# Mixture-of-experts kernel: layout and number of the gate scratch copies, place of the gate work and of the w1 low halves

**Profile.** How to read it: one execution, slowest core, us unless ns; L and a number is a source line. 1 busy time by engine, 2 the same in 40 slices (tenths; PEclk the granted TensorE clock), 3 DMA queues, 4 the chain that set the end, 5 groups by cost and what they waited for, 6 DMA issues and landing times.

```text
span 131.2 us, 1767 instructions
## 1 busy us (share of the span) xinstructions
PE 111.9 (85%) x572; PEld 86.5 (66%) x572; DVE 74.7 (57%) x186; ACT 62.9 (48%) x142; POOL 60.9 (46%) x71
## 2 busy tenths in 40 slices
PE   6899999789999999999998999200499999999960
PEld 2578779687799799998996787000275676767410
DVE  0113482998389985999499876300005657566630
ACT  4144705869546756664565747100043565565210
POOL 3014445310496977594779920000893365565200
PEclk9965555799999999999999999965558999999998
DMA  1898940005649200669716999629994100000003
GB/s 48 223 230 266 291 124 0 0 8 144 159 126 165 48 5 5 148 123 175 145 61 125 133 149 145 137 79 144 130 153 131 34 10 0 0 0 0 0 0 80
DMA packets 14860, 12.94 MB, mean 99 GB/s; under 512 B 1058, under 2 KB 14756, under 8 KB 14820
## 3 DMA queue, kind: packets, MB, share of 16 engines
q1 hardware_dynamic: 14848, 12.84, 47.0%
q10 hardware_dynamic: 4, 0.00, 0.0%
HBM read 12.25 MB, written 0.59 MB: 98 GB/s over the span
## 4 chain that ended last, share of the span: by engine, by line
PE 61%; DMA 14%; DVE 10%; SPq 8%; issue 2%; POOL 1%; ACT 1%; POOLq 0%; ACTq 0%
PE psB L829 13%; PE psA L829 13%; PE psR L851 12%; DMA gate_rows<-gT 9%; SPq L339 5%; DMA gate_cols<-gate_rows 5%; PE psY L851 5%; PE psR L780 3%; PE psA L809 3%; SPq L333 3%; PE psR L772 2%; DVE lin L698 2%; PE psM L787 2%; PE psX L761 2%; DVE act L722 1%
## 5 line engine op out<-in xcount | busy, mean ns | idle before, releaser
L425 POOL TENSOR_TENSOR actg<-act,gate_cols 128x512 f32<-128x512 f32 x31 | 39.3, 1279 | 35.1 <-DMA gate_cols<-gate_rows 24.0
L698 DVE TENSOR_SCALAR lin<-psB,one_b1b 128x256 f32<-128x256 f32 (+1 forms) x48 | 25.9, 567 | 36.1 <-PE psB L829 36.1
L515 ACT ACTIVATE psA<-psA,lim_b1a 128x256 f32<-128x256 f32 (+1 forms) x48 | 24.6, 518 | 42.6 <-PE psA L829 42.6
L851 PE MATMUL psR<-actg,w_sb 128*128 128x512 f32 x32 | 17.6, 653 | 10.8 <-POOL actg L425 10.8
L829 PE MATMUL psA<-xn_hi,w_hi 128*128 128x256 f32 (+1 forms) x48 | 23.5, 490 | 0.7 <-DVE act L722 0.7
L722 DVE SCALAR_TENSOR_TENSOR act<-lin,psA 128x512 f32<-128x512 f32 x32 | 21.9, 684 | 1.1 <-DVE lin L698 0.4
L521 ACT ACTIVATE psA<-psA,limit_col 128x512 f32<-128x512 f32 x32 | 21.2, 662 | 1.0
L851 PE MATMUL psY<-actg,w_sb 128*128 128x256 f32 x64 | 17.3, 393 | 0.0
L829 PE MATMUL psB<-xn_hi,w_hi 128*128 128x256 f32 (+1 forms) x48 | 17.2, 358 | 0.0
L851 PEld LDWEIGHTS psR<-actg,w_sb 128*128 128x128 f32 x32 | 6.5, 206 | 14.6 <-POOL actg L425 11.6
L829 PE MATMUL psA<-xn_lo,w_hi 128*128 128x256 f32 (+1 forms) x48 | 16.0, 334 | 0.0
(11 more groups left out here) (94 smaller groups left out, 136.4 us busy)
## 6 DMA issues: line engine op xcount, KB each, us to landing
gate_cols<-gate_rows SPq DMA_DIRECT2D x16, 512.0 KB, 10.4
w_sb<-in_L_ffn_w SPq DMA_DIRECT2D x4, 512.0 KB, 8.2
w_sb<-in_L_ffn_w SPq DMA_DIRECT2D x4, 256.0 KB, 8.1
x_sb<-in_x SPq DMA_DIRECT2D x1, 256.0 KB, 5.4
out<-y_sb SPq DMA_DIRECT2D x8, 32.0 KB, 5.1
out<-y_sb SPq DMA_DIRECT2D x4, 64.0 KB, 1.8
x_sb<-in_x SPq DMA_DIRECT2D x1, 192.0 KB, 2.7
x_sb<-in_x SPq DMA_DIRECT2D x1, 64.0 KB, 2.0
```

The source lines that it names most:

```text
L425: nc.gpsimd.tensor_tensor(actg[:, u % SUM_DEPTH, w].rearrange("p (r n) -> p r n", r=r), act[:, u % ACT_DEPTH, w].rearrange("p (r n) -> p r ...
L515: last = nc.scalar.activation(psA[u % 2][:, o], psA[u % 2][:, o], ACT.Relu, scale=-1.0, bias=lim_b1a[:, e0 + k:e0 + k + 1])
L698: last = nc.vector.tensor_scalar(lin[:, v % 2, o], psB[v % 2][:, o], one_b1b[:, e0 + k:e0 + k + 1], LIMIT + 1.0, ALU.add, ALU.min)
L851: last = nc.tensor.matmul(bank[:, 0:n], w2_sb[:, e0 + k, :], actg[:, u % SUM_DEPTH, part(c, k)], start=False, stop=(e0 + k == E - 1))
```

**Timings so far.**

- time, median of 3 runs: 134.24 us
- the profiled execution: its time, its span: 133.0 us, 131.2 us
- busy PE (matmuls): 111.9 us, 85%
- busy DVE (VectorE): 74.7 us, 57%
- busy ACT (ScalarE): 62.9 us, 48%
- busy POOL (GpSimd): 60.9 us, 46%
- granted TensorE clock, mean: 0.88
- chain that ended last: PE, DMA, DVE, SyncE queue: 61%, 14%, 10%, 8%

**Computes.**

```python
xw = jnp.einsum('ntd,dh->nth', x, Wx) + b                 # N=T=32, D=H=128
hs: next_h = tanh(xw_t + prev_h @ Wh)                     # 32 steps, h0 = cond
xn = hs * rsqrt(mean(hs * hs) + 1e-5) * norm_scale
logits = xn @ wg + bg                                     # 1024 x 16
vals, idx = top_k(logits, 4); gates = softmax(vals)
gate_full = einsum('tke,tk->te', one_hot(idx, 16), gates)
h = einsum('th,ehd->etd', xn, w1) + b1                    # 16 experts, 128 -> 256
a = minimum(h[..., ::2], 7.0); b = clip(h[..., 1::2], -7.0, 7.0)
s = a * sigmoid(1.702 * a) * (b + 1.0)
y = einsum('eti,eih->eth', s, w2) + b2
out = x + hs + einsum('eth,te->th', y, gate_full)         # float32 throughout
```

**Patch.** The scratch is laid out as [copy, pair, expert, token], so that the experts of one pair lie in one run; the write puts four copies, and each quarter of the partitions reads its own, experts 0 to 3 (runs of 4 KB) and 4 to 15 (12 KB) apart: eight DMAs a pair. `gate_cols` has the pair's place ahead of the expert. The gates of pairs 1 to 3 are summed, inverted and scaled in one unit, one earlier than before (6, 10, 14), and transposed in 7, 11 and 15, ahead of the down product; ScalarE copies them behind that unit's activations. Pair 3 is spread ahead of the stores of chunk 0. VectorE's low halves of w1 for pairs of experts 3 to 7 go to GpSimd, which does both halves of them before its loop.

```diff
-    W1_AHEAD, W1_LOW_AHEAD = 5, 3
+    W1_AHEAD, W1_SHARED = 5, 3
...
-    GATES, GATES_T = [[k] + [v + 3 + k for v in STATS[1:]] for k in (0, 1)]
+    GATES, GATES_T = [[k] + [v + 2 + k for v in STATS[1:]] for k in (0, 1)]
...
-    GATE_GROUPS = 4
-    EQ = E // GATE_GROUPS
+    GATE_GROUPS = [(0, 4), (4, E)]
+    COPIES = 4
+    PC = P // COPIES
...
-        gate_rows = nc.dram_tensor("gate_rows", [E, NT * P], F32)
-        gate_cols = sb("gate_cols", [P, E, 3 * 2 * P])
+        gate_rows = nc.dram_tensor("gate_rows", [COPIES, NQ, E, PW], F32)
+        gate_cols = sb("gate_cols", [P, 3, E, PW])
...
-                for k in range(e0 // EQ, (e0 + r - 1) // EQ + 1):
-                    eng.wait_ge(cols_loaded[q][k], 16)
+                for k, (e_from, e_to) in enumerate(GATE_GROUPS):
+                    if e_from < e0 + r and e0 < e_to:
+                        eng.wait_ge(cols_loaded[q][k], 16 * COPIES)
...
-                sp.dma_start(gate_rows[:, qc], gT[:, qc]).then_inc(rows_written, 16)
+                sp.dma_start(gate_rows[:, q, :, :].rearrange("c e t -> e c t"),
+                             gT[:, qc].rearrange("e (o t) -> e o t", o=1).to_broadcast([E, COPIES, PW])
+                             ).then_inc(rows_written, 16)
...
-                for k in range(GATE_GROUPS):
-                    es = slice(k * EQ, (k + 1) * EQ)
-                    sp.dma_start(gate_cols[:, es, gate_slice(q)],
-                                 gate_rows[es, qc].partition_broadcast(P)).then_inc(cols_loaded[q][k], 16)
+                for k, (e_from, e_to) in enumerate(GATE_GROUPS):
+                    for c in range(COPIES):
+                        sp.dma_start(gate_cols[c * PC:(c + 1) * PC, GATE_HALF[q], e_from:e_to, :],
+                                     gate_rows[c, q, e_from:e_to, :].partition_broadcast(PC)
+                                     ).then_inc(cols_loaded[q][k], 16)
...
-            for q in range(3):
+            for q in range(NQ):
                 spread_gates(q)
             sp.wait_ge(x_read, psX_turn(("out", 0)))
             store_rows(0)
-            spread_gates(3)
...
@@ GpSimd
+            for p in range(W1_SHARED, NP):
+                for a in range(2):
+                    w1_low(p, a)
             for v in range(NU - 1 + POOL_LAG):
...
-                if v + W1_LOW_AHEAD < NP:
-                    w1_low(v + W1_LOW_AHEAD)
...
@@ ScalarE
-                for q in at(GATES_T, u - 1):
-                    copy_gates(q)
...
                 for t in steps_at(u, 1):
                     tanh(t)
+                for q in at(GATES_T, u):
+                    copy_gates(q)
...
@@ VectorE
-                for q in at(GATES, v):
-                    gates_sum(q)
                 for q in at(RSTD, v):
                     route_top(q)
                 for q in at(RSTD, v - 1):
                     route_hot(q)
-                for q in at(GATES, v):
-                    gates_inverse(q)
...
-                if v + W1_LOW_AHEAD < NP:
-                    w1_low(v + W1_LOW_AHEAD)
                 for q in at(RSTD, v):
                     route_index(q)
                 for q in at(GATES, v):
+                    gates_sum(q)
+                    gates_inverse(q)
                     gates_scale(q)
...
@@ TensorE
-                        pe.wait_ge(w1_ready, (e0 + r - 1) // 2 + 1)
+                        pe.wait_ge(w1_ready if v < W1_SHARED else w1_half_ready, w1_low_count(v, 0))
...
                 for t in steps_at(v, 1):
                     step(t)
+                for q in at(GATES_T, v):
+                    transpose_gates(q)
                 if v >= LAG:
                     down(v - LAG)
                 for q in at(RSTD, v):
                     lay_rstd(pair_group(q))
-                for q in at(GATES_T, v):
-                    transpose_gates(q)
```

More of the change, by code:

```diff
@@ L178, in adaln_rnn_moe_kernel @@
         rows_written = sem("rows_written")
-        cols_loaded = [[sem(f"cols_loaded{q}_{k}") for k in range(GATE_GROUPS)] for q in range(NQ)]
+        cols_loaded = [[sem(f"cols_loaded{q}_{k}") for k in range(len(GATE_GROUPS))] for q in range(NQ)]
         x_mm = sem("x_mm")
@@ L249, in y_bank, with by_pair @@
             return psR if c == NC - 1 else psY
-        def gate_slice(q):
-            k = GATE_HALF[q]
-            return slice(k * PW, (k + 1) * PW)
         def gate_block(u, o):
             c, e0, r = unit(u)
-            k = GATE_HALF[first_pair(c)] * PW
-            n = CHUNKS[c] * P
+            k = GATE_HALF[first_pair(c)]
             if r > 1:
-                return gate_cols[:, e0:e0 + r, k:k + n]
-            return gate_cols[:, e0, k + o.start:k + o.stop]
+                return gate_cols[:, k, e0:e0 + r, :]
+            return gate_cols[:, k + o.start // PW:k + o.stop // PW, e0, :]
+        def by_pair(t):
+            return t.rearrange("p (r n) -> p r n", n=PW)
         def gates_here(eng, u):
@@ L267, in gates_here, with w1_low_count @@
             for q in range(first_pair(c), first_pair(c + 1)):
-                for k in range(e0 // EQ, (e0 + r - 1) // EQ + 1):
-                    eng.wait_ge(cols_loaded[q][k], 16)
+                for k, (e_from, e_to) in enumerate(GATE_GROUPS):
+                    if e_from < e0 + r and e0 < e_to:
+                        eng.wait_ge(cols_loaded[q][k], 16 * COPIES)
+        def w1_low_count(p, a):
+            return p + 1 if p < W1_SHARED else 2 * p - W1_SHARED + a + 1
         def steps_at(u, slot):
@@ L401, in xn_low, with w1_low @@
                                         xn_hi[:, group_cols(g)].bitcast(F32), ALU.subtract).then_inc(xn_ready, 1)
-            def w1_low(p):
-                pool.wait_ge(w1_hi_ready, 2 * p + 2)
+            def w1_low(p, a):
+                pool.wait_ge(w1_hi_ready, 2 * p + a + 1)
                 pe_ = slice(2 * p, 2 * p + 2)
-                nc.gpsimd.tensor_tensor(w1_lo[:, pe_, 1, :], w1_sb[:, pe_, 1::2], w1_hi[:, pe_, 1, :].bitcast(F32),
+                nc.gpsimd.tensor_tensor(w1_lo[:, pe_, a, :], w1_sb[:, pe_, a::2], w1_hi[:, pe_, a, :].bitcast(F32),
                                         ALU.subtract).then_inc(w1_half_ready, 1)
@@ L423, in gate_product @@
                 w = slice(0, width(u))
[L424 to L430, removed]
+                nc.gpsimd.tensor_tensor(by_pair(actg[:, u % SUM_DEPTH, w]), by_pair(act[:, u % ACT_DEPTH, w]),
+                                        gate_block(u, w), ALU.mult).then_inc(actg_done, 1)
+            w1_low(0, 1)
             power_rstd(0)
-            w1_low(1)
+            w1_low(1, 1)
             power_rstd(1)
-            w1_low(2)
+            w1_low(2, 1)
             power_expo(0)
             place_expo(0)
+            for p in range(W1_SHARED, NP):
+                for a in range(2):
+                    w1_low(p, a)
             for v in range(NU - 1 + POOL_LAG):
@@ L738, in _ @@
             for o in pieces(u):
-                nc.vector.tensor_tensor(actg[:, u % SUM_DEPTH, o], act[:, u % ACT_DEPTH, o], gate_block(u, o),
+                nc.vector.tensor_tensor(by_pair(actg[:, u % SUM_DEPTH, o]), by_pair(act[:, u % ACT_DEPTH, o]), gate_block(u, o),
                                         ALU.mult).then_inc(actg_tail, 1)
@@ L935, in _ @@
                     if c == 0:
-                        pe.wait_ge(w1_half_ready, (e0 + r - 1) // 2 + 1)
+                        pe.wait_ge(w1_half_ready, w1_low_count(v, 1))
                     up(v, 1, psB[v % 2], b_mm)
```

**Estimate beforehand.** PE was taken to set the pace nearly everywhere except at the turn to the last chunk. 134.24 - 10.8 (stop) - 3.2 (slow clock after it) = 120.2 us, taken as 120.5, range 118.0 to 124.5.

**After the run.** Change in run time: -6.6%.

The changed kernel takes 125.61 us in the median of 4 runs (before, beside them: 134.54); the ratio is 0.934 with an interval of 0.926 to 0.943. It is faster, by 8.9 us, where 14 were forecast. Chips differ by a per cent or two, so what follows compares by ratio to the kernel before on the same chip; ratios leave out executions that took over 1.5% longer than the fastest of their kernel.

A forecast was written before the change was run, and what follows sets the result against it.

The forecast's parts named there:

- The stop and what follows it: Turn to last chunk: TensorE's 10.8 us wait for the first gate product goes, plus 3.2 us of slow clock after it.
- The reason given for the stop: SyncE queue issues four stores from 71.96 us for 6.63 us, so pair 3's scratch write starts only at 78.64.
- the queue's earlier traffic: Pair 3's scratch write: its 7.4 us to landing includes this traffic; 3 to 5 us taken after the change.
- Gates made one unit earlier, near 71.3 us: Last pair's gates, with their spread ahead of the stores: the scratch write then starts about 7 us earlier.
- a few tenths: Gates summed within one unit: VectorE may be held this long (us) for GpSimd's product of hot and exponentials; so 120.5.
- First four experts there at 79 to 81 us: Last pair's spread: write 3 to 5 us, first four experts 4 to 5, ahead of PE's stop at 82.7 us.
- The w1 low halves on GpSimd: Moving them changes little: GpSimd idles before its first product at 34.6 us; VectorE loses five operations of 0.42 us.
- The way to a slower kernel: Copies into 32 partitions at half rate: 13 us spreads become 26, last gates near 100 us, 142 us; chance of slower 0.03.

**Why the prediction was wrong.**

**What the measured outcome came from.** The kernel is faster because the gate scratch and its copy in SBUF are laid out so that a pair's experts form one run, 4 and 12 KB in place of 1 KB; the runs' length and their distance in the scratch changed together. That alone, on the kernel before, with one copy, measured a ratio of 0.915 (120.1 us; the kernel before beside it 131.9). The spreads of 2 MB then went at up to 423 GB/s in the best slice of 40 where none had passed 175, and the stop of TensorE ahead of the last chunk, 10.8 us, was gone. The gain would have been larger without another part: with the gates of pairs 1 to 3 put back one unit and all else of the change kept, the ratio is 0.903 (120.8 us), against 0.934 for the whole change (125.6). So the early gates cost 3 per cent, about 4 us, and 8.9 us were gained where 14 were forecast.

**The stop and what follows it go, 10.8 and 3.2 us: right in size.** From the opening of the last chunk's sum to the end of the span the kernel took 49.6 us before and 35.8 after, 13.8 less, where 14.0 were summed. The two terms hold one by one: from that opening to the first down product were 11.9 us and are 1.05, 10.9 less; from the first down product to the end were 37.7 us and are 34.8, 2.9 less. That second part was read from 8.49 busy us at 0.62 of full clock, 92 to 102 us, and the matmuls bear it out: those of 512 columns started 0.43 us apart from 95.8 to 97.9 us, and 0.23 apart at the same place of the changed kernel. The changed kernel's table by stretches has full clock and no gap ahead of that place:

```profile
78.50:88.00 9.50, 9.50 (x42) 7.39 (x40) 6.51 (x10) 5.74 (x9) 6.42 (x6) 1.00 0.87 208
```

**The reason given for the stop: wrong, and the right size was luck.** The prediction put the stop to the SyncE queue, which issues four stores for 6.63 us ahead of pair 3's write. With the spread moved ahead of those stores and nothing else changed the kernel took 0.994 of the time; the write was issued at 75.00 us and landed at 85.76 (before, 78.64 and 86.01). What held the write was the spread of the pair before it, still moving at some 130 GB/s, and the same traffic stretched the issue of the stores: with the new layout alone, in the old order, they took 1.84 us, the stop was 0.8 us and the ratio 0.916. The prediction had noted the queue's earlier traffic and the longer runs, but as a side term of the write's landing, not as the cause. The time came out right on this point because the change contains the true cause as well.

Where it bears on this: the Trainium skill, "DMA: Bandwidth & Descriptors", Rules for kernel authors, says to use transfers of 128 partitions and at least 1 MiB, and that two transfers to disjoint halves of the partitions are not worth the bother. The runs agree, for quarters: one copy read by all 128 partitions in two transfers (0.5 and 1.5 MB) measured 0.915, four quarters in eight transfers 0.916, and the highest slice was 423 GB/s against 278 in the changed kernel's. The same page, Specifications, gives 512 B as the least transfer for full rate. The weight loads agree: the slice in which most packets held 512 B moved 291 GB/s. The spreads do not: with runs of 1 KB no slice passed 175 GB/s, so for this pattern the measurement decides, and 1 KB was not enough.

**Gates made one unit earlier, near 71.3 us, for "a few tenths" of hold: this step failed, and it is the miss.** The prediction moved them ahead by the length of a unit, from 73.9 us, and took nothing off for TensorE, which asks for the gates a unit earlier too; the few tenths stood for VectorE's wait for GpSimd. In fact TensorE, which works in program order, stood 1.9, 1.6 and 2.5 us ahead of its three later gate transposes, 6.0 us in all. The way to the opening of the last chunk's sum grew by 5.8 us: these 6.0, and 0.4 for a gate product, less 0.7 of waits that went. VectorE is the reason, from the timeline of the changed kernel for unit 14 (start, us, what):

```profile
71.28 0.87 DVE L703 TENSOR_SCALAR lin<-psB,one_b1b 128x256 f32<-128x256 f32 x2
72.07 0.97 DVE L615 CAST top_f<-top_i 128x8 f32<-128x8 uint32 x1
73.07 0.77 DVE L620 TENSOR_TENSOR hot<-iota_e,top_f 128x128 f32<-128x128 f32 x1
73.77 0.68 DVE L723 SCALAR_TENSOR_TENSOR act<-lin,psA 128x512 f32<-128x512 f32 x1
74.42 0.29 DVE L629 TENSOR_REDUCE gate_sum<-hot 128x32 f32<-128x128 f32 x1
74.62 0.15 DVE L630 TENSOR_REDUCE den<-expo 128x2 f32<-128x8 f32 x1
74.81 0.17 DVE L634 RECIPROCAL inv<-den 128x2 f32<-128x2 f32 x1
75.01 0.65 DVE L639 TENSOR_TENSOR gates<-gate_sum,inv 128x32 f32<-128x32 f32 x1
```

```profile
72.95 0.28 PE L830 MATMUL psB<-xn_lo,w_hi 128*128 128x256 f32 x1
75.71 0.39 PE L821 MATMUL psX<-ident,gates 128*16 128x128 f32 x2 [2.48 <-DVE gates L639]
```

Unit 14, like unit 10, is one in which VectorE also makes `top_f` and `hot`, 1.7 us of work ahead of the gates; in the unit after it, where the gates were made before, it has none of that. TensorE is through with its part at 73.2 us; the gates are there at 75.7. In unit 6 `top_f` and `hot` took 0.45 us, but VectorE then waited 1.7 us for GpSimd's product of `hot` and the exponentials, the hold that had been put at a few tenths:

```profile
46.09 0.28 DVE L629 TENSOR_REDUCE gate_sum<-hot 128x32 f32<-128x128 f32 x1 [1.73 <-POOL hot L401]
```

The write of pair 3 was issued at 76.53 us, not 71.3. It still came in time, for the fast spread had left that much room: the early gates bought nothing, and their waits were paid. With the gates put back, 5.3 of the 6.0 us went, and the last chunk still started without a stop. With the transposes moved behind the down product the ratio was 0.918, so the waits shrink by what TensorE has to do in the meantime and no more. Whether another order of VectorE's work inside the unit would have had the early gates ready in time, no run shows.

**First four experts there at 79 to 81 us: measured 83.1,** from the write's late start; the write (1.9 us) was quicker than the 3 to 5 taken, and the spread (4.6 us) within its 4 to 5. This was later than the 82.7 us at which TensorE had stopped, and no stop followed, for TensorE, itself late, asked for the first product at 88.4.

**The w1 low halves on GpSimd: not tried alone.** The kernel with the gates put back carries them, the new order and the gate work in one unit beyond the layout; it measured 0.903 (0.893 to 0.913) against 0.916 (0.910 to 0.923) for the layout alone, intervals that overlap. So together they cost nothing; whether one of them gives a part of that difference stays open.

**The way to a slower kernel, spreads into quarters of the partitions at half the rate and 142 us: did not happen.** In the changed kernel the four quarters ran at 208 and 214 GB/s in two stretches, against 129 in one of before (shown first, then 214):

```profile
68.00:82.00 14.00, 13.61 (x65) 10.72 (x64) 11.26 (x21) 8.43 (x15) 7.88 (x8) 1.00 0.87 129
```

```profile
64.30:73.00 8.70, 8.70 (x60) 7.82 (x60) 6.32 (x22) 4.48 (x11) 4.52 (x5) 1.00 0.93 214
```

Quarters are slower than one spread over all 128 partitions, 302 GB/s in such a stretch (64.4 to 70.4 us of the kernel with one copy), but by a third and not by half, and the longer runs outweigh it.

**What to carry to other kernels.**

When a queue seems busy with issuing small things at the wrong moment, ask first what holds it: work out bytes and rate of the transfer under way, and see whether the late small transfer lands just as the large one ends. Then its rate is the cause and its place in the order is not. And before a producer is moved a unit earlier, list what its engine does in that unit: an in-order consumer pays the lateness at each turn, and where the consumer has room the move buys nothing.

**What the runs showed of the hardware.**

Spreads of the same 2 MB from DRAM to all 128 partitions went at 129 to 141 GB/s in runs of 1 KB, and with one copy in runs of 4 and 12 KB at 302 over a stretch and 390 to 423 in the best slices. The weight loads at the start of the kernel before reach 266 GB/s in the slice with most rows of 1 KB (w1) and 291 in the one with most rows of 512 B. The packets themselves say the same: one of 1 KB took 57 ns in the mean while w1 was loaded and 89 in the spreads; the median was 46 in both, but 4% took over 100 ns in the first and 30% in the second. So it is not the length of a run by itself: that every partition reads the same few KB, or the distance of 4 KB from run to run in the old scratch, may have its part. With four copies at 1 KB the mean was 69 ns and 18% took over 100. The long layout changed length and distance together, and no run here parts them.

A write of 16 KB behind 2 MB of slow spread on the same queue took 10.8 us to land; in the changed kernel, with no spread under way, 64 KB took 1.9.

Four quarter spreads are not free: with long runs the highest slice was 278 GB/s in eight transfers of 32 partitions, 423 in two of 128, and the queue was issuing 3.6 us instead of 0.8. Here none of that was on the path.

The clock row of the kernel after reads 9 from the start, where that of before reads 5 in slices 4 to 7, yet the matmuls of 256 columns at 19 to 24 us start 0.21 us apart in both, and 0.12 us apart later on. In that stretch the row of the kernel after did not show what the matmuls did; their spacing is the surer sign.
